# One-core target attention: the order of TensorE's work within a step, and who loads and spreads ahead of it

### What is the reference?

```python
q = (target_item @ W_q).reshape(b, H, HD)
k = (history_sequence @ W_k).reshape(b, S, H, HD)
v = (history_sequence @ W_v).reshape(b, S, H, HD)
scores = jnp.einsum('bhd,bshd->bhs', q, k) / SCALE
scores = jnp.where(mask[:, None, :] == 0, NEG, scores)
attn = jax.nn.softmax(scores, axis=-1)
out = jnp.einsum('bhs,bshd->bhd', attn, v).reshape(b, A)
return out @ W_o
```

### What was edited?

It does the following.

- PE: `step` now issues both groups of scores of pair q+1 right behind `place(q)`, with one stage of the round's projections between them: `transpose_target(r + 2)` at ring 2, `combine(r + 1)` at ring 0, `outputs(q - 1)` at ring 1. Only then come the wait for `expanded`, `turn_context`, and both halves of the context back to back. The first step does `combine(1)` at its end. `outputs` writes into the free end of `ps_u` in place of `ps_y`. The last full round's `outputs` stands behind the last step. `step(1, ...)` is now ahead of the loop, whose body begins at ring 2.
- `u_sb` has two buffers, used by round in turn, and `copy_combined` waits for the spreads of one round earlier.
- ACT: `copy_target` moves to ring 2, `store` to ring 1 and the last `store` of a full round behind `finish` of the last pair.
- SP: the mask of pair p+1 is loaded where that of pair p was; pair 0's right ahead of it. The load of the targets moves to ring 2 and to pair 0.
- POOL: `spread` comes ahead of `mask_bias`, which waits for `max_ready` in place of `exp_done`; the store moves to ring 2.
- The idle transposes are 68 in place of 96.

The diff, without its blank lines:

```diff
@@ -33,7 +33,7 @@
     BIG = 3e38
     INV_SCALE = float(HD) ** -0.5
     LOOPS = (NP - 1) // RING - 1
-    IDLE_TURNS = 96
+    IDLE_TURNS = 68
     assert D == P and GROUP * J == P and S == T * J and NP == RING * (LOOPS + 1) + 1
@@ -70,7 +70,7 @@
         out_sb = sb("out_sb", [ROUND, D])
         x_sb = sb("x_sb", [ROUND, D])
         x_t = sb("x_t", [P, ROUND])
-        u_sb = sb("u_sb", [P, H, ROUND])
+        u_sb = [sb(f"u_sb{n}", [P, H, ROUND]) for n in range(2)]
         w_in = sb("w_in", [P, 4, P])
         w_t = sb("w_t", [P, 3, P])
         w_qk = sb("w_qk", [P, H, P])
@@ -142,6 +142,13 @@
             for n, w in enumerate((w_q, w_k)):
                 sp.dma_start(w_in[:, n, :], w).then_inc(qk_loaded, 16)
             sp.dma_start(x_sb[:, :], target[0:ROUND, :]).then_inc(x_loaded, 16)
+            def load_mask(p):
+                wait(sp, bias_ready, p - RING + 1)
+                rows = mask[p * Q:(p + 1) * Q, :]
+                sp.dma_start(mask_sb[p % RING][:, :],
+                             rows.unsqueeze(1).broadcast_to([Q, H, S])).then_inc(mask_loaded[p % RING], 16)
             for p in range(NP):
                 for i in range(2):
                     g = 2 * p + i
@@ -151,17 +158,16 @@
                         sp.dma_start(
                             hist[g % SLOTS][:, t0:t1, :], history_v[g * P:(g + 1) * P, t0:t1, :],
                         ).then_inc(hist_loaded[g % SLOTS][h], 16)
-                    if i == 0:
-                        wait(sp, bias_ready, p - RING + 1)
-                        rows = mask[p * Q:(p + 1) * Q, :]
-                        sp.dma_start(mask_sb[p % RING][:, :],
-                                     rows.unsqueeze(1).broadcast_to([Q, H, S])).then_inc(mask_loaded[p % RING], 16)
+                    if i == 0 and p == 0:
+                        load_mask(0)
+                    if i == 0 and p + 1 < NP:
+                        load_mask(p + 1)
                     if p == 0 and i == 0:
                         for n, w in ((2, w_v), (3, w_o)):
                             sp.dma_start(w_in[:, n, :], w).then_inc(vo_loaded, 16)
-                if p % RING == 1 and p // RING + 1 < NR:
-                    r = p // RING + 1
-                    wait(sp, x_t_done, r)
+                if (p == 0 or p % RING == 2) and (p + 1) // RING + 1 < NR:
+                    r = (p + 1) // RING + 1
+                    sp.wait_ge(x_t_done, r)
                     sp.dma_start(x_sb[0:rows_of(r), :],
                                  target[r * ROUND:r * ROUND + rows_of(r), :]).then_inc(x_loaded, 16)
             sp.wait_ge(out_stored, 16 * NR)
@@ -188,7 +194,7 @@
                 pool.wait_ge(u_copied, p // RING + 1)
                 wait(pool, scores_done, 2 * (p - RING) + 2)
                 at = (p % RING) * PAIR
-                source = u_sb[:, :, at:at + PAIR].rearrange("p h (i a b) -> p a i b h", i=2, a=A)
+                source = u_sb[(p // RING) % 2][:, :, at:at + PAIR].rearrange("p h (i a b) -> p a i b h", i=2, a=A)
                 for k in range(4):
                     wait(pool, u_pad_ready, 16 * p + 4 * k)
@@ -205,23 +211,24 @@
                                    ALU.is_equal, ALU.mult).then_inc(bias_ready, 1)
             pool.wait_ge(sel_ready, 3)
+            spread(0)
+            spread(1)
+            pool.wait_ge(u_pad_ready, 32)
             mask_bias(0)
             mask_bias(1)
-            pool.wait_ge(bias_ready, 2)
-            spread(0)
-            spread(1)
             for p in range(NP):
                 if p + 2 < NP:
-                    pool.wait_ge(exp_done, p + 1)
-                    pool.wait_ge(u_pad_ready, 16 * p + 32)
+                    pool.wait_ge(bias_ready, p + 2)
+                    spread(p + 2)
+                    pool.wait_ge(u_pad_ready, 16 * p + 48)
+                    pool.wait_ge(max_ready, p + 1)
                     mask_bias(p + 2)
-                    pool.wait_ge(bias_ready, p + 3)
-                    spread(p + 2)
-                if p % RING == 1 and p > RING:
+                if p % RING == 2 and p > RING:
                     r = p // RING - 1
                     pool.wait_ge(y_copied, r + 1)
                     pool.dma_start(out[r * ROUND:(r + 1) * ROUND, :], out_sb[:, :]).then_inc(out_stored, 16)
-            for r in range((NP - 1) // RING - 1, NR):
+            for r in range(NR - 2, NR):
                 pool.wait_ge(y_copied, r + 1)
                 pool.dma_start(out[r * ROUND:r * ROUND + rows_of(r), :],
                                out_sb[0:rows_of(r), :]).then_inc(out_stored, 16)
@@ -301,30 +308,31 @@
             def outputs(q):
                 pe.wait_ge(ctx_t_copied, q)
                 for h in range(H):
-                    mm = pe.matmul(ps_y[0:ROUND, P:P + D], ctx_t[:, h, :], w_vo[:, h, :],
+                    mm = pe.matmul(ps_u[0:ROUND, H * ROUND:H * ROUND + D], ctx_t[:, h, :], w_vo[:, h, :],
                                    start=(h == 0), stop=(h == H - 1))
                 mm.then_inc(y_done, 1)
-            def step(q, ring, r, first=False, ahead=True, combines=True):
-                after = (ring + 1) % RING
+            def step(q, ring, r, first=False, ahead=True, targets=True):
                 place(q)
                 if ahead:
-                    scores(q + 1, after, 0)
+                    scores(q + 1, (ring + 1) % RING, 0)
+                if targets and (ring == 2 or first):
+                    transpose_target(r + 2 if ring == 2 else 1)
+                if targets and ring == 0 and not first:
+                    combine(r + 1)
+                if ring == 1 and not (isinstance(r, int) and r == 0):
+                    outputs(q - 1)
+                if ahead:
+                    scores(q + 1, (ring + 1) % RING, 1)
                 pe.wait_ge(expanded, q + 1)
                 if not first:
                     pe.wait_ge(ctx_copied, 2 * q)
                     turn_context()
                 context(ring, 0)
-                if ring == 0 and combines:
-                    transpose_target(r + 1)
-                if ring == 0 and not first:
-                    outputs(q)
-                if ahead:
-                    scores(q + 1, after, 1)
-                if ring == 0 and combines:
-                    combine(r + 1)
                 context(ring, 1)
+                if first:
+                    combine(1)
             transpose_target(0)
             pe.wait_ge(w_t_copied, 1)
@@ -350,13 +358,14 @@
             for i in range(2):
                 scores(0, 0, i)
             step(0, 0, 0, first=True)
+            step(1, 1, 0)
             with pe.Fori(0, LOOPS) as r:
-                step(3 * r + 1, 1, r)
                 step(3 * r + 2, 2, r)
                 step(3 * r + 3, 0, r + 1)
-            step(NP - 3, 1, NR - 2)
-            step(NP - 2, 2, NR - 2)
-            step(NP - 1, 0, NR - 1, ahead=False, combines=False)
+                step(3 * r + 4, 1, r + 1)
+            step(NP - 2, 2, NR - 2, targets=False)
+            step(NP - 1, 0, NR - 1, ahead=False, targets=False)
+            outputs(NP - 1)
             pe.wait_ge(ctx_copied, 2 * NP)
             turn_context()
             outputs(NP)
@@ -373,8 +382,8 @@
             def copy_combined(r):
                 act.wait_ge(u_done, r + 1)
-                wait(act, u_pad_ready, 16 * RING * r)
-                act.copy(u_sb[:, :, :], ps_u[:, 0:H * ROUND].rearrange("p (h n) -> p h n", h=H)).then_inc(u_copied, 1)
+                wait(act, u_pad_ready, 16 * RING * (r - 1))
+                act.copy(u_sb[r % 2][:, :, :], ps_u[:, 0:H * ROUND].rearrange("p (h n) -> p h n", h=H)).then_inc(u_copied, 1)
             def exponent(p):
                 act.wait_ge(max_ready, p + 1)
@@ -411,7 +420,7 @@
             def store(r):
                 act.wait_ge(y_done, r + 1)
                 wait(act, out_stored, 16 * r)
-                act.copy(out_sb[:, :], ps_y[0:ROUND, P:P + D]).then_inc(y_copied, 1)
+                act.copy(out_sb[:, :], ps_u[0:ROUND, H * ROUND:H * ROUND + D]).then_inc(y_copied, 1)
             copy_target(0)
             of_head = (ps_s[0], ps_s[1], ps_s[2], ps_c[0])
@@ -432,13 +441,15 @@
                 expand(q)
                 if q >= 1:
                     copy_context(q - 1)
-                if q % RING == 0 and q // RING + 1 < NR:
-                    copy_target(q // RING + 1)
-                if q % RING == 0 and q >= RING:
-                    store(q // RING - 1)
-                if q % RING == 0 and q // RING + 1 < NR:
-                    copy_combined(q // RING + 1)
+                r = q // RING
+                if (q == 0 or q % RING == 2) and (q + 1) // RING + 1 < NR:
+                    copy_target((q + 1) // RING + 1)
+                if q % RING == 0 and r + 1 < NR:
+                    copy_combined(r + 1)
+                if q % RING == 1 and r >= 1:
+                    store(r - 1)
             finish(NP - 1)
+            store(NR - 2)
```

### What did one profiled run look like?

How to read it: one execution, slowest core, us unless ns; L and a number is a source line. 1 busy time by engine, 2 the same in 40 slices (tenths; PEclk the granted TensorE clock), 3 DMA queues, 4 the chain that set the end, 5 groups by cost and what they waited for, 6 DMA issues and landing times.

```text
span 764.1 us, 41709 instructions
## 1 busy us (share of the span) xinstructions
PE 578.2 (76%) x18665; PEld 449.7 (59%) x18665; DVE 520.7 (68%) x577; ACT 280.0 (37%) x909; POOL 305.7 (40%) x1123
## 2 busy tenths in 40 slices
PE   6877777777787777778777777878767777877776
PEld 5655665556566565556556555656656555655655
DVE  4475767776866767876776777686676777677660
ACT  2142334334433433433333433443343443343342
POOL 3624343453443344344344334344434434534420
PEclk9999999999999999999999999999999999999998
DMA  8578688788889788798978879898988979897940
GB/s 339 213 260 296 247 315 297 287 316 303 312 285 334 261 289 324 279 337 293 328 265 316 309 275 313 299 330 289 330 270 286 329 278 334 279 324 266 318 143 6
DMA packets 49808, 219.18 MB, mean 287 GB/s; under 512 B 5888, under 2 KB 16656, under 8 KB 49760
## 3 DMA queue, kind: packets, MB, share of 16 engines
q1 hardware_dynamic: 49056, 217.60, 80.1%
q0 software_dynamic: 704, 1.05, 0.4%
HBM read 217.58 MB, written 1.05 MB: 286 GB/s over the span
## 4 chain that ended last, share of the span: by engine, by line
PE 41%; ACT 17%; DVE 14%; DMA 10%; issue 9%; POOL 7%; SPq 1%; POOLq 0%; DVEq 0%; ACTq 0%
ACT p_pad L391 16%; PE ps_c L287 15%; PE ps_s L256 11%; DMA mask<-r_mask 10%; DVE blocks L456 8%; PE ps_p L270 7%; POOL u_pad L200 6%; PE ps_y L297 4%; DVE probs_t L480 3%; DVE weights L476 2%; PE ps_p L349 2%; POOL bias L204 1%; PE ps_y L304 1%; ACT probs L382 1%; DMA w_in<-L_rec_W_o 1%
## 5 line engine op out<-in xcount | busy, mean ns | idle before, releaser
L456 DVE STREAM_TRANSPOSE blocks<-hist 128x1536 f32<-128x1536 f32 (+1 forms) x256 | 454.4, 1812 | 6.4 <-DMA hist<-r_history_sequence 6.4
L200 POOL COPY u_pad<-u_sb 32x32 f32<-32x32 f32 x1024 | 233.6, 228 | 60.6
L287 PE MATMUL ps_c<-hist,p_pad 64*32 64x128 f32 x12800 | 221.4, 274 | 5.3 <-issue 4.8
L391 ACT ACTIVATE p_pad<-ps_p,own 128x200 f32<-128x200 f32 x512 | 169.7, 442 | 116.1 <-PE ps_p L270 116.1
L204 POOL TENSOR_SCALAR bias<-mask 128x200 f32<-128x200 int32 x64 | 56.4, 881 | 371.5 <-DMA mask<-r_mask 369.8
L256 PE MATMUL ps_s<-blocks,u_pad 128*32 128x200 f32 x4096 | 202.0, 338 | 0.0
L287 PEld LDWEIGHTS ps_c<-hist,p_pad 64*32 64x32 f32 x12800 | 185.3, 106 | 26.7 <-issue 19.4
L465 DVE CUSTOM_DVE_ANT_0 neg_score<-ps_s,bias 128x200 f32<-128x200 f32 x64 | 23.4, 366 | 198.9 <-PE ps_s L256 198.9
L256 PEld LDWEIGHTS ps_s<-blocks,u_pad 128*32 128x32 f32 x4096 | 121.0, 110 | 52.2 <-issue 8.8
L270 PE MATMUL ps_p<-probs_t,place_sel 128*64 128x112 f32 x1024 | 65.2, 271 | 82.8 <-DVE probs_t L480 82.8
L270 PEld LDWEIGHTS ps_p<-probs_t,place_sel 128*64 128x64 f32 x1024 | 51.3, 140 | 100.1 <-DVE probs_t L480 71.6
(11 more groups left out here) (42 smaller groups left out, 122.3 us busy)
## 6 DMA issues: line engine op xcount, KB each, us to landing
hist<-r_history_sequence SPq DMA_DIRECT2D x128, 832.0 KB, 7.9
hist<-r_history_sequence SPq DMA_DIRECT2D x128, 768.0 KB, 6.6
mask<-r_mask SPq DMA_DIRECT2D x64, 100.0 KB, 5.1
x_sb<-r_target_item SPq DMA_DIRECT2D x21, 48.0 KB, 9.0
out<-out_sb POOLq DMA_DIRECT2D x21, 48.0 KB, 4.5
w_in<-L_rec_W_q SPq DMA_DIRECT2D x1, 64.0 KB, 1.8
w_in<-L_rec_W_k SPq DMA_DIRECT2D x1, 64.0 KB, 2.2
w_in<-L_rec_W_v SPq DMA_DIRECT2D x1, 64.0 KB, 5.2
```

Source lines behind the costliest of these rows:

```text
L200: pool.tensor_copy(to, source[Q * c:Q * c + Q, a]).then_inc(u_pad_ready, 1)
L287: mm = pe.matmul(ps_c[alpha][at:at + Q, 0:D], p_pad[ring][rows, t + par, i, :], hist[2 * ring + i][rows, t + par, :], start=(t == 0), stop ...
L391: op = act.activation(p_pad[p % RING][:, :, :, H * k:H * k + H].rearrange("p t i h -> p (t i) h"), source[:, k // 4], ACT.Copy, scale=own[ ...
L456: dve.transpose(blocks[g % BLOCKS][:, t0:t1].rearrange("p t c k -> p (t c k)"), hist[g % SLOTS][:, t0:t1, :].rearrange("p t d -> p (t d)") ...
```

### What were the times without the change?

| | us |
|---|---|
| median of 3 runs (lowest, highest) | 766.93 (765.03, 769.29) |
| the profiled execution: its time | 765.87 |
| the profiled execution: its span | 764.1 |

### Faster or slower?

Run time went down by 16.5%.

The changed kernel takes **640.51 us** (median of 4 runs, 639.73 to 645.03), the kernel before 766.72 (4 runs): a ratio of 0.8352, 95% interval 0.8302 to 0.8402. The prediction was 623, with 590 to 664 as its range. The profiled execution, to which the terms of the sum are compared, took 645.03 us with a span of 643.2; it is the slowest of the four.

A forecast was written before the change was run, and what follows sets the result against it. It took a closed loop through ACT's expand as the bound, then history loads at 9.0 us per pair: place(1) 40.8 + loop 558 + instruction stalls 4.8 + end 17.9 + around the span 1.8 = 623 us, range 590 to 664.

The forecast's parts named there:

- The loop through expand: Closed loop place, expand, context, second scores, maximum, place: mean 11.08 us per step; without it the engines need 8.5.
- The next bound is the history: History loads at 381 GB/s take 8.9 us per pair, rounded up to a cadence of 9.0 us.
- The sum's cover for expand: PE's two scores, lasting until T + 9.7, were to hide expand, ending at T + 9.1; half a microsecond to spare.
- T: The moment when DVE has turned the last quarter of pair q+1, from which the step's times are counted.
- (a): Rival in the loop: engines bind, loads deliver over 400 GB/s, cadence 8.5 to 8.7 us, 592 to 604 us; chance 0.20.
- (b): Rival in the loop: history binds at 355 to 358 GB/s, cadence 9.5 to 9.6 us, 654 to 660 us; chance 0.20.
- (c): Rival: each pair's first load lands 6.6 us after release, 10.2 us per step, 697 us; chance 0.10 together with (e).
- (d): Rival: the same first load lags 7.9 us, 11.5 us per step, 778 us, so slower; chance 0.03.
- (e): Rival: expand or masks still hold PE, loop stays some 10.5 us, about 716 us; chance 0.10 together with (c).
- the traffic theory: DMA traffic sets the 9.25 us step: 617 to 623 us without later masks, 640 to 670 with first loads released later.

The follow-up runs named there:

- the half loads: Changed kernel with every history load after the first three pairs cut to 6 of its 12 or 13 blocks: 589.22 us.
- the run with the late release: Changed kernel with each pair's first loads waiting for the whole context of three pairs earlier, not its first half: 636.24 us.
- order: Kernel before with only both groups of the next pair's scores moved ahead of PE's wait for expand: 741.57 us.
- feed: Kernel before with only the mask loaded one pair ahead, spread ahead of bias, and two u_sb: 749.49 us.

### Why was the prediction right, and where not?

The number held because the two large steps did, and in one point by luck (the idle transposes, below). **The loop through expand** is cut as described, to within tenths: the engines' own cadence was worked out as 8.5 and is 8.45 once the history is out of the way. **The next bound is the history**: the wait went to DVE's turns (66 us; I had said 20 to 50). The rate was taken as 381 GB/s and came out at 369 over the middle; the cadence is 9.245 in place of 9.0, inside the forecast's 8.8 to 9.3, and over the 55 steps measured that is 13.5 us of the 22 between 623 and the profiled 645. The sum's cover for expand was reckoned too thin by its own rows: T + 5.26, 1.04 to expand's start and 2.65 for it are T + 8.95, not T + 9.1, and in the step shown 1.3 us were left. Of the rivals, (a) is what the half loads show and not what the kernel does; (b), 355 to 358 GB/s, falls with 369 GB/s over 500 us here, and with 374 in the run with the late release; (c) and (d), the lag, fall with that same run; (e) falls with the waits for expand and scores.

The figure of 358 GB/s per core as the binding side, which the Trainium skill states ("DMA: Bandwidth & Descriptors", section "Where 436 GB/s comes from"), does not hold for this core in the middle of this kernel either: it moved 369 GB/s.

The smaller terms, for the profiled execution: place(0) was put at 28.4 and place(1) at 40.8. Three rows of the changed kernel's timeline, PE alone:

```profile
28.23 0.99 PE L277 MATMUL ps_p<-probs_t,place_sel 128*64 128x112 f32 x16 [3.17 <-DVE probs_t L491]
...
39.91 1.07 PE L277 MATMUL ps_p<-probs_t,place_sel 128*64 128x112 f32 x16 [2.04 <-DVE probs_t L491]
...
64.11 1.14 PE L294 MATMUL ps_c<-hist,p_pad 64*32 64x128 f32 x36 [4.71 <-issue]
```

Place(1) is at 39.91. The third row is part of the term that was mis-sized: "PE's stalls on its own instructions in the context, 4.8 us in all, stay". They are 13.3, all but one (1.2 us, at 626.78) in the first 90 us. Why they grew is not shown; that the context is now issued in one piece is a guess, and with half of the history's bytes they were 6.9. Behind such stalls the clock falls too (granted clock 0.51 from 66 to 68 us). The five steps from place(1) to place(6) take 59.1 us, where 45 and the 4.8 stood in the sum. The end was put at 17.9 us from place(63) (627.34) and took 15.9: the first of the two last stores landed in 1.8 us, not 3.5, and held ACT's last copy by about half a microsecond. So the 22 us are 13.5 in the middle, 9.3 in the first five steps and 1.9 in the last two, less 0.9 at the start and 2.0 at the end.

**The step that failed**, though the number held, is in the start: "28 idle transposes of 13.43/96 go: -3.9 us". The time is right (place(0) at 28.23 for 28.4), but I costed them as time alone. Their number also decides whether the loop's instructions are fetched again: without this part the changed kernel takes 771 us and the whole gain is lost. Had the prediction been asked for the change without that line, it would have said 627. That the change takes away 28 and not another number is what saved the forecast, and it knew nothing of that: this is luck. It also lacked the **clock**: I wrote that a lost cover for masks or spread costs 0.3 us per step; at the new cadence it costs some 86 to 90 us in all (726.9 to 730.5 for 640.5): PE waits for `u_pad` again (66.6 us in the profiled execution), and slow work at the lower clock comes on top.

What stays open is why the steady state is 9.1 to 9.2 and not 8.45. It is the history's traffic (half the bytes remove it), but neither bytes at the margin (no masks: no change) nor the release of the first load (later: no loss) move it as a simple limit would, and both forecasts of the traffic theory for such edits missed. At the mean of 420 GB/s of the start a pair would take 8.1 us; the queue and the engines are so near to each other, with three pairs of buffer, that each one's lumps may delay the other. More buffers would test that; it wasn't tried, since they would change the slots that the loop's code names.

### What carries over to other kernels?

Parts of a change that look like a sum may be a chain: order and feed gave 22 and 14 us alone and 126 together, so ask of each part what it uncovers, and expect that pauses of TensorE can be paid again in a lower clock, as here. Where a long loop runs on TensorE, count its instructions as well as their time, and look at the instruction queue's packets on the page: a line that moves the loop by a fifth of a block cost 130 to 340 us here, and short instructions in place of long ones (same number) kept it right while the start became shorter. A DMA share of 0.97 doesn't prove that fewer bytes will help.

### What did the runs show of the hardware that was not expected?

- With PE's loop of some 1740 instructions, the blocks of code moved were 16 or 17, 98 or 187, by nothing but the number of instructions ahead of the loop; the times were 640.5, 771.1 and 980.3 us for the changed kernel (68, 96, 40), and 763 to 767 and 948.8 for the one before (96, 68). That the body then lies on one block too many is worked out from the counts; where it lies was not seen. With 40 nine blocks are fetched in each pass, with 96 nine in every second pass; why is open.
- In the run with 40 the granted clock fell too, to a mean of 0.837 of full speed over the span, against 0.988: pauses for instructions are paid twice where the clock falls behind them.
- Removing 6.25 MB of small packets changed neither the DMA share (0.97) nor the time.
- The length of one pause of TensorE did not tell whether the clock falls. In the changed kernel one of 3.17 us (ahead of the place at 28.23) and one of 1.57 us (ahead of 320.98) left the granted clock at 1.00, and after one of 2.04 us (ahead of 39.91) it was 0.50 from 42 to 44 us; in the run with the order alone it fell in the second of two pauses of 1.64 and 2.15 us, with one place between them.
